# Attention and a feedforward block on one core: two neighbouring units share the bank of weighed sums, and the stored sums are read back after the rows of m

**Profiler page.** One profiled execution on the slowest core, in us unless ns is written; L12 is line 12 of the kernel. 1 busy time (PEld: TensorE's weight loads), 2 busy tenths in 40 slices (PEclk: granted clock), 3 DMA queues, 4 the chain that ended last, 5 costly groups with the idle time before them and its releaser, 6 DMA issues.

```text
span 813.4 us, 16958 instructions
## 1 busy us (share of the span) xinstructions
PE 768.1 (94%) x6564; PEld 307.3 (38%) x6564; DVE 704.1 (87%) x954; ACT 645.0 (79%) x1201; POOL 259.2 (32%) x327
## 2 busy tenths in 40 slices
PE   5369999999999999999999999999999998999995
PEld 3123333333333333333333333333333332447874
DVE  5898889999999889999998899999999997356762
ACT  2507888888888888888888888888888886776773
POOL 5601645744343567444302210000000000134673
PEclk9558999999999999999999999999999999999998
DMA  6951011164331112644300005422000000011111
GB/s 169 173 100 55 20 45 46 47 201 72 51 67 47 44 46 73 199 99 98 46 20 21 19 18 155 68 47 46 21 20 21 20 10 30 20 36 33 42 34 45
DMA packets 35539, 49.31 MB, mean 61 GB/s; under 512 B 13955, under 2 KB 23428, under 8 KB 34438
## 3 DMA queue, kind: packets, MB, share of 16 engines
q1 hardware_dynamic: 31074, 37.07, 20.1%
q0 software_dynamic: 2592, 9.44, 3.7%
q10 hardware_dynamic: 1796, 1.76, 0.8%
HBM read 32.25 MB, written 15.99 MB: 59 GB/s over the span
## 4 chain that ended last, share of the span: by engine, by line
DVE 56%; PE 37%; DMA 2%; issue 2%; ACT 1%; POOL 1%; ACTq 0%; SPq 0%; POOLq 0%; DVEq 0%
DVE mx L843 54%; PE ps L1080 11%; PE ps L1051 9%; PE ps L1061 6%; PE ps L1205 3%; PE ps L1199 3%; PE ps L1101 2%; DMA m_rows<-mparts 1%; PE ps L1142 1%; PE ps L1007 1%; PE ps L1012 1%; PE ps L1003 1%; DMA q_parts<-qkp 1%; PE ps L1129 1%; POOL rs L596 1%
## 5 line engine op out<-in xcount | busy, mean ns | idle before, releaser
L843 DVE TENSOR_REDUCE mx<-ps 128x2 f32<-128x1024 f32 x512 | 617.8, 1221 | 46.0 <-PE ps L1051 46.0
L714 ACT ACTIVATE pr<-ps 128x512 f32<-128x512 f32 x1024 | 552.3, 600 | 97.0 <-PE ps L1061 49.1
L1051 PE MATMUL ps<-kx,qx 62*128 62x512 f32 x1024 | 382.0, 466 | 22.6 <-DMA qx<-q_parts 10.4
L1061 PE MATMUL ps<-qx,kx 64*128 64x512 f32 x1024 | 380.2, 454 | 2.8 <-DMA qx<-m_rows 2.8
L1080 PE MATMUL ps<-pr,vst 128*9 128x256 f32 (+1 forms) x3840 | 311.8, 397 | 0.0
L1051 PEld LDWEIGHTS ps<-kx,qx 62*128 62x128 f32 x1024 | 154.2, 192 | 256.2 <-DVE mx L843 221.6
L1061 PEld LDWEIGHTS ps<-qx,kx 64*128 64x128 f32 x1024 | 152.8, 186 | 22.4 <-ACT pr L714 12.4
L554 POOL CAST mparts<-mt 128x32 fp32r<-128x32 f32 x32 | 6.7, 209 | 394.8 <-DVE mt L858 394.8
L1080 PEld LDWEIGHTS ps<-pr,vst 128*9 128x9 f32 x3840 | 57.1, 88 | 170.6 <-issue 101.6
L1205 PE MATMUL ps<-wdn,wst 128*128 128x128 f32 x256 | 32.6, 278 | 0.8 <-ACT wst L732 0.8
L1205 PEld LDWEIGHTS ps<-wdn,wst 128*128 128x128 f32 x256 | 30.1, 192 | 2.4 <-ACT wst L732 2.0
(11 more groups left out here) (102 smaller groups left out, 392.4 us busy)
## 6 DMA issues: line engine op xcount, KB each, us to landing
kx<-k_parts SPq DMA_DIRECT2D x64, 128.0 KB, 4.3
qx<-q_parts SPq DMA_DIRECT2D x124, 64.0 KB, 3.1
q_parts<-qkp SPq DMA_DIRECT2D x21, 256.0 KB, 5.4
wst<-L_ffn_up_weights POOLq DMA_DIRECT2D x9, 512.0 KB, 4.2
wst<-L_ffn_down_weights POOLq DMA_DIRECT2D x9, 512.0 KB, 4.7
k_parts<-qkp SPq DMA_DIRECT2D x8, 512.0 KB, 4.7
o_sums<-osb SPq DMA_DIRECT2D x128, 18.0 KB
o_in<-o_sums SPq DMA_DIRECT2D x16, 144.0 KB
```

Source lines behind the costliest of these rows:

```text
L714: nc.scalar.activation(pr[:, 2 * (s % 3) + n // 2, n % 2, :], ps[:, SCORE_BANKS[scores.place("s", s, n)], :], ACT.Exp).then_inc(exp_done, 1)
L843: nc.vector.tensor_reduce(mx[:, c // STEPS % 2, :, c % STEPS, k], ps[:, MAX_BANKS[maxima.place("max", c, k)], :], AX.X, ALU.max).then_inc( ...
L1051: nc.tensor.matmul(banks[:, side, :], side_rows(qx, SROWS, side)[:, g, j, t * P:(t + 1) * P], side_rows(kx, SROWS, side)[:, g, j, k * 512: ...
L1061: nc.tensor.matmul(ps[:, SCORE_BANKS[scores.place("s", s, n)], :], side_rows(kx, ROWS, side)[:, g, j, kt * P:(kt + 1) * P], side_rows(qx, ...
```

**Starting point.**

| what | value |
|---|---|
| median of 3 runs | 816.61 us |
| the profiled execution: its time, its span | 815.26 us, 813.4 us |
| mean granted TensorE clock | 0.968 of full speed |
| TensorE matmuls busy | 768.1 us (94%) |
| VectorE busy | 704.1 us (87%), of it 617.8 in 512 reductions (L843) |
| ScalarE busy | 645.0 us (79%), of it 552.3 in exp (L714), 19.0 in 32 copies of bank 5 (L695) |
| chain that ended last | VectorE 56%, TensorE 37%, DMA 2% |

**Reference program.**

```python
h = layernorm(x)                                  # x: (4, 1024, 128)
q, k, v = split(h @ W_qkv + b_qkv)                # 16 heads of 8
energy = einsum('bqhe,bkhe->bqhk', q, k)
attn = softmax(energy) / sqrt(128)
o = einsum('bihv,bvhd->bihd', attn, v).reshape(B, N, E)
x = x + layernorm(o @ W_out + b_out)
y = gelu(butterfly(layernorm(x) @ W_exp + b_exp) + up_bias)
y = butterfly(y) @ W_con + b_con + down_bias
return x + layernorm(y)
```

**Change tried.** The weights of v become 18 columns wide for each head: in even groups v and the constant stand in columns 0 to 8 with nine zeros behind, in odd groups the zeros stand first. Two neighbouring units (an even and an odd group) are added up into the same bank, 18 rows for each head; the bank begins and is copied once for two units. A unit's first step is computed in one piece of 512 columns only where it begins the bank. The stores are half as many and twice as large. The two first reads of the stored sums are issued behind the rows of m of unit 30 instead of ahead of them. The tile that they are read into is now the space of `qkp`. The values of v are written by two additions for four tiles instead of one, and the setup of `vst` is one memset of twice the size and two more.

```diff
-        vst = sb("vst", [P, 2, KT, NG, HG, VW])
+        vst = sb("vst", [P, 2, KT, NG, HG, 2 * VW])
-        o_in = sb("o_in", [2 * HG * VW, 2, 2, TB])
+        o_in = qkp[0:2 * HG * VW, 0, :, :].rearrange("p i n -> p (i n)").bitcast(FP32).rearrange(
+            "p (s j t) -> p s j t", s=2, j=2)
...
+        def v_place(b, t0, odd):
+            return vst[:, b % 2, t0:t0 + 4, odd::2, :, odd * VW:odd * VW + D]
...
-            def store_o(u):
+            def store_o(n):
...
-                    sp.dma_start(o_dram[b * NG + g, half, h * VW:(h + 1) * VW, :],
-                                 osb[32 * h:32 * h + VW, u % 2, :]).then_inc(o_stored[u % 2], 16)
+                    sp.dma_start(o_dram[b * NG + g:b * NG + g + 2, half, h * VW:(h + 1) * VW, :],
+                                 osb[32 * h:32 * h + 2 * VW, n % 2, :]).then_inc(o_stored[n % 2], 16)
...
-                    store_o(u - 1)
+                    if u % 2 == 0:
+                        store_o(u // 2 - 1)
+                if u + 1 < UNITS:
+                    load_m_rows(u + 1)
                 if u == UNITS - 3:
                     load_o(0)
                     load_o(1)
-                if u + 1 < UNITS:
-                    load_m_rows(u + 1)
...
-            nc.gpsimd.memset(vst[:, :, :, :, :, :].rearrange("p s t g h c -> p (s t g h c)"),
-                             math.sqrt(E)).then_inc(vones_ready, 1)
+            nc.gpsimd.memset(vst[:, :, :, :, :, :].rearrange("p s t g h c -> p (s t g h c)"), 0.0).then_inc(vones_ready, 1)
             pool.wait_ge(vones_ready, 1)
+            for odd in range(2):
+                nc.gpsimd.memset(vst[:, :, :, odd::2, :, odd * VW + D:(odd + 1) * VW]
+                                 .rearrange("p s t g h c -> p (s t) g (h c)"), math.sqrt(E)).then_inc(vones_ready, 1)
+            pool.wait_ge(vones_ready, 3)
...
-                    if n == 1 and s % STEPS == 1 and s > 1:
-                        copy_o(s // STEPS - 1)
+                    if n == 1 and s % (2 * STEPS) == 1 and s > 1:
+                        copy_o(s // (2 * STEPS) - 1)
...
+            def add_bv(b, t0, bank):
+                for odd in range(2):
+                    last = nc.vector.tensor_tensor(v_place(b, t0, odd), v_values(bank, odd), v_bias(odd), ALU.add)
+                last.then_inc(v_ready, 1)
...
             def weigh_v(s, part):
...
-                if s < 0 or (kt == 0 and part == 0):
+                begins = kt == 0 and u % 2 == 0
+                if s < 0 or (begins and part == 0):
                     return
-                t = slice(0, QH) if kt == 0 else slice(part * QH // 2, (part + 1) * QH // 2)
-                if part == 0 or kt == 0:
+                t = slice(0, QH) if begins else slice(part * QH // 2, (part + 1) * QH // 2)
+                if part == 0 or begins:
                     pe.wait_ge(exp_done, HG * (s + 1))
-                if kt == 0:
-                    pe.wait_ge(o_bank_free, u + 1)
+                if begins:
+                    pe.wait_ge(o_bank_free, u // 2 + 1)
...
                 for h in range(HG):
-                    last = nc.tensor.matmul(ps[32 * h:32 * h + VW, 5, t], vst[:, b % 2, kt, g, h, :],
+                    last = nc.tensor.matmul(ps[32 * h:32 * h + 2 * VW, 5, t], vst[:, b % 2, kt, g, h, :],
                                             pr[:, 2 * (s % 3) + h // 2, h % 2, t],
-                                            start=(kt == 0), stop=(kt == STEPS - 1 and part == 1))
+                                            start=begins, stop=(kt == STEPS - 1 and u % 2 == 1 and part == 1))
```

More of the change, by code:

```diff
@@ L291, in parts_of, with v_values, v_bias @@
             return (2, 3, 4)[which]
+        def v_place(b, t0, odd):
+            return vst[:, b % 2, t0:t0 + 4, odd::2, :, odd * VW:odd * VW + D]
+        def v_values(bank, odd):
+            return bank.rearrange("p (t g h c) -> p t g h c", t=4, g=NG, h=HG)[:, :, odd::2]
+        def v_bias(odd):
+            return bv[:, :].rearrange("p (g h c) -> p g h c", g=NG, h=HG)[:, odd::2].unsqueeze(1).to_broadcast([P, 4, 2, HG, D])
         def piece_of(kind, b, half):
@@ L366, in load_m_rows @@
                     sp.dma_start(m_rows(u, side), m_of_side(u, side)).then_inc(m_loaded[u % 2], 16)
-            def store_o(u):
-                b, half, g = u // (2 * NG), u // NG % 2, u % NG
-                sp.wait_ge(o_bank_free, u + 2)
+            def store_o(n):
+                b, half, g = n // NG, n // 2 % 2, n % 2 * 2
+                sp.wait_ge(o_bank_free, n + 2)
                 for h in range(HG):
-                    sp.dma_start(o_dram[b * NG + g, half, h * VW:(h + 1) * VW, :],
-                                 osb[32 * h:32 * h + VW, u % 2, :]).then_inc(o_stored[u % 2], 16)
+                    sp.dma_start(o_dram[b * NG + g:b * NG + g + 2, half, h * VW:(h + 1) * VW, :],
+                                 osb[32 * h:32 * h + 2 * VW, n % 2, :]).then_inc(o_stored[n % 2], 16)
             def load_o(t):
                 for slot in range(2):
-                    sp.wait_ge(o_stored[slot], OST * 2 * (t + 1))
+                    sp.wait_ge(o_stored[slot], OST * (t + 1))
+                if t == 0:
+                    sp.wait_ge(k_stored, KST * B)
+                    for h in range(2):
+                        sp.wait_ge(q_stored[h], QST * B)
                 if t >= 2:
@@ L422, in _ @@
             load_o(4)
-            store_o(UNITS - 1)
+            store_o(UNITS // 2 - 1)
             for t in range(5, BLOCKS):
@@ L533, in split_piece @@
                 if kind == "v":
[L534 to L538, removed]
+                    for odd in range(2):
+                        last = nc.gpsimd.tensor_tensor(v_place(b, 4 * half, odd), v_values(new, odd), v_bias(odd), ALU.add)
+                    last.then_inc(piece_split, 1)
                     return
@@ L689, in read_piece, with copy_o @@
                                          bias=bqk[:, w:w + 1]).then_inc(piece_read, 1)
[L691 to L695, removed]
+            def copy_o(n):
+                act.wait_ge(pv_done, STEPS * 2 * (n + 1))
+                if n > 1:
+                    act.wait_ge(o_stored[n % 2], OST * (n // 2))
+                nc.scalar.copy(osb[:, n % 2, :], ps[:, 5, :]).then_inc(o_bank_free, 1)
             for c in range(LEAD):
@@ L720, in _ @@
             nc.scalar.activation(first_use[:, :], one[:, :], ACT.Gelu)
-            copy_o(UNITS - 1)
+            copy_o(UNITS // 2 - 1)
             act.wait_ge(ffn_w_ready, 2)
@@ L832, in _ @@
                 part2(1 - i // 2, slice(i % 2 * QH, (i % 2 + 1) * QH), ps[:, bank, :])
-            dve.wait_ge(vones_ready, 1)
+            dve.wait_ge(vones_ready, 3)
             dve.wait_ge(v_mm, 2)
             for k in range(2):
-                add_bv(0, 4 * k, 4 * k + 4, ps[:, k, :])
+                add_bv(0, 4 * k, ps[:, k, :])
             nc.vector.memset(ps[:, 5, :], 0.0).then_inc(o_bank_free, 1)
@@ L1193, in hidden @@
                 if first:
-                    pe.wait_ge(o_bank_free, UNITS + 1)
+                    pe.wait_ge(o_bank_free, UNITS // 2 + 1)
                 if i == 0:
```

**After the run.** Run time went down by 1.1%.

| kernel | median us | runs (lowest to highest) | ratio to before, 95% interval |
|---|---|---|---|
| before | 817.32 | 4 (815.84 to 818.11) | |
| after | 808.71 | 4 (807.49 to 809.00) | 0.9894 [0.9874, 0.9914] |

The change takes 8.6 us off the median. The two profiled executions lie closer together: 813.4 us of span before, 807.1 after.

A forecast was written before the change was run, and what follows sets the result against it. VectorE was taken to set the pace until the last maxima. Gains of 4.5 + 2.5 + 4.5 less 0.7 us of costs made 10.8 us, so 805.8 us was predicted, range 802.0 to 809.5.

The forecast's parts named there:

- terms for the gains: 4.5 us at nine odd boundaries free of pieces, 2.5 us at six beside pieces, 4.5 us near the end.
- terms for what the change costs: About 0.5 us for wider weights and 0.2 us for two additions for v; together 0.7 us.
- the order of transfers near the end: Near unit 30: with the reads of stored sums behind the rows of m, VectorE's stall goes; about 4.5 us gained.
- the odd boundary: Odd units' first step, now split: 9 x 0.50 = 4.5 us free of the next batch's pieces, 2.5 us for six beside them.
- the copy is hidden: At unit boundaries: ScalarE's 0.59 us copy of the weighed sums is mostly hidden.
- the premise that VectorE sets the pace: Until the last maxima: 16 reductions of 1.22 us plus two short operations, about 19.9 us a unit; TensorE's weight loads wait.
- the term for the wider weights: Loads of 18 instead of 9 columns grow slightly from 88 ns, hidden where TensorE waits; about 0.5 us in tail and beside pieces.
- The start: Before the start: two additions for v instead of one cost about 0.2 us; the doubled GpSimd memset has idle time behind it.

**Why the prediction was right or wrong.**

It was predicted 805.8 us (802.0 to 809.5), faster; it came to 808.71. Direction and range held, and one premise was wrong. Its terms for the gains were near; the terms for what the change costs were too small, together by some 2.5 us.

**The main cause of the gain** is the order of transfers near the end: with the reads alone moved behind m, the kernel went from 816.69 to 811.46 us, 5.2 of the 8.6 us. Four reads of 144 KB stood ahead of the small rows of m for unit 30; these came late, and TensorE and VectorE stood still. Without them ahead, the unit that held the stall fell from 23.47 to 18.79 us. The prediction gave this 4.5 us; the trace has 4.7.

The second cause is the odd boundary, where VectorE waited 0.50 us for products delayed by a first step computed in one piece. From the kernel with the reads moved to the changed one, units 4 to 30 fell from 553.59 to 549.86 us, 3.7 us net of what the wider weights cost. Relative to a kernel with equally wide weights and nothing shared they took 5.9 us less (555.79 to 549.86), 0.42 us for each of their 14 odd boundaries; in that kernel the memsets of the weights also stood later, and the same move in the changed kernel lengthened this stretch by 0.45 us, so 5.5 to 5.9 us belong to the boundaries. The prediction expected 7.0 us for 15, with 0.5 us at boundaries free of pieces (the projections of the next batch) and less beside pieces. All boundaries gave about the same, the ones beside pieces too (24.21 to 23.89 us, net, for one such unit, 19.91 to 19.63 for one without). And the wait of 0.50 us is not all gain: the reduction ahead of it had started early, 1.14 us behind its predecessor instead of 1.22, so a boundary is worth 0.42. That 0.08 was not subtracted.

**That the copy is hidden** was right for the changed kernel; for the one before it probably wasn't. In the changed kernel an extra copy of 0.6 us at every odd boundary moved units 4 to 30 by 0.3 us, no more than traces without it differ. But with the first steps whole again and the bank still shared, VectorE's wait was 0.28 us instead of 0.50. So of the 5.9 us the shared bank gave 3.2 before any step was split, and the split 2.8 on top, where the prediction put all of it down to the split. That the 3.2 us are the copy, which delays the exp that the next scores wait for, is read from the timeline; the copy was not removed alone. The split hides the copy, because TensorE then has 0.63 us of its own work there.

**The step that failed is the premise that VectorE sets the pace, and with it the term for the wider weights.** The prediction read the profile's idle time before the weight loads, released by the reductions, as slack of TensorE, and booked 0.5 us for loads of 18 columns. The chain of waits of the kernel before has the contrary, in two rows (start us, us, what): a stretch where TensorE has only the maxima's products, and an inner one.

```profile
31.90 18.07 DVE mx L843 x16
...
140.17 13.28 DVE mx L843 x11
```

The first is 1.13 us for a reduction, the second 1.21. VectorE can do it in 1.13 us, with TensorE's clock granted at half there; beside the other products it takes 1.21 at the full clock. What paces it is seen in the timeline of the changed kernel:

```profile
336.42 0.49 PE L1066 MATMUL ps<-kx,qx 62*128 62x512 f32 x1
...
336.77 0.40 PE L1066 MATMUL ps<-kx,qx 62*128 62x512 f32 x1
337.09 0.14 PEld L1098 LDWEIGHTS ps<-pr,vst 128*18 128x18 f32 x8 [0.37 <-issue]
337.10 0.63 PE L1098 MATMUL ps<-pr,vst 128*18 128x256 f32 x8
337.65 0.18 PEld L1066 LDWEIGHTS ps<-kx,qx 62*128 62x128 f32 x1 [0.42 <-DVE mx L858]
```

The last product for a reduction ends at 337.17, and that reduction starts at 337.20. The load of the next weights at 337.65 is marked as 0.42 us idle behind VectorE, but in that time the products of v were streaming (337.10 to 337.73). The trace shows no gap of TensorE there. Measured: with the weights 18 columns wide and nothing else different in the loop, units 4 to 30 took 2.2 us longer (1.8 if the later memsets had a part in it). So the boundaries give 5.9 us and the width takes 2.2 back; the net 3.7 us stand against the 7.0 - 0.5 that were predicted.

**The start** was booked as 0.2 us, for the second addition of v; the doubled memset was booked as nothing, since GpSimd had idle time behind it. In the trace the doubled memset on GpSimd runs from 1.57 to 5.50 us instead of to 3.58, and the memset behind it moves to 6.15 to 8.10. Three small copies of VectorE last until about its end (0.66, 0.63 and 0.60 us instead of 0.2), the scales come behind it, and the normalization starts at 10.28 us instead of 9.76. That 0.5 us is the memset's: with the memsets in a gap it starts at 9.77. The first reduction starts at 32.94 instead of 31.90 us. The other half of this 1.0 us is not explained: in three traces with the memset at this place the reduction starts at 32.33, 32.94 and 33.25 us, and with the memsets in the gap at 32.35, where the time is 808.36 us, not told apart from 808.71.

A further 1.0 us of the profiles' difference, in unit 1, is the clock of TensorE. The windows view (us, PE busy, granted clock, DMA share, GB/s), first before, then after:

```profile
68.20:71.40 3.20, 3.20 (x34) 1.00 0.00 0
```

```profile
68.20:71.40 3.20, 3.20 (x16) 0.50 0.00 0
```

In the kernel before the clock is at its full level (2.4 GHz) from 68.1 us, in the profiled run of the changed one it stays at half (1.2 GHz) until about 71.5; in the kernel with the reads moved alone it rose in between. In the changed kernel with its odd first steps whole, which has the same setup, the clock rose at 69.5 us, and unit 1 took 21.37 us and not 21.97. The Trainium skill, TensorE: Matmul & The Clock Gate, "What's actually happening", says that the moment of the rise varies from run to run; by that, this 1.0 us belongs to the runs that were profiled and not to the change. The traces agree: with the same setup the rise came at 69.5 us in one kernel and at 71.5 in another.

Without that clock, the stretches add up to 3.7 + 4.7 - 1.0 for the later start = 7.4 us, against 8.6 us between the medians. The mean clocks of the executions bear on the rest. The kernel before had spans of 813.4 to 814.4 us at a mean clock of 0.968 and of 816.2 to 816.4 at 0.964; the changed one had 805.6 at 0.969 and 806.5 to 807.1 at 0.967. Between the highest clocks that is 7.8 us, near the 7.4. That the clock makes up the rest of the 8.6 us is argued, not shown.

**What to carry to other kernels.**

An idle time printed before a weight load is slack only if no product was streaming in it; the better test of what paces a loop is how soon each engine's instruction starts behind the one that releases it, and how fast it goes elsewhere in the kernel with less company. Where a stall sits at a unit boundary, look for the step that is computed differently there: it may delay two engines at once, and computing it like the others can hide the other engine's work too. Large loads that nobody needs yet belong behind the small transfer that the next unit waits for.

**What the runs showed of the hardware.**

- The load of narrow fp32 weights isn't free and grows with the columns: 88 ns for 9, 96 ns for 18, 186 to 192 ns for 128. In a loop paced by TensorE, 9 more columns cost 4 to 5 ns for each group of four heads: 1.8 to 2.2 us over 27 x 16 groups.
- A memset on GpSimd stopped some of VectorE's instructions for as long as it ran: a scaling of 128x128 that takes 0.34 us took 4.05 us from the memset's start to its end. Others went on: in the kernel with the memset in the gap, additions that read PSUM took the same 0.75 us beside GpSimd's memset of `qx`. The Trainium skill, GPSIMD Engine Reference, section Specifications, says that GpSimd's SBUF interfaces are shared with VectorE, with contention for some forms of VectorE instructions; by that, both observations fit if the scaling is one of these forms, which no run here shows.
- The Trainium skill, PSUM — Partial Sum Buffer, "The four PSUM rules", states that a first product of a sum clears the written marks of its whole region, not only of its own columns. By it, a first step can't be split into two halves that both begin the sum; in odd units the bank is already begun. By the same rule a split in which only the first half begins the sum would do, at even boundaries too. No run here shows either.
